# 16-head attention: the products for the row maxima placed evenly in all 13 steps of a unit

## The diff under test

The pairs are placed by a plan: in each of the 13 steps one pair stands behind the third score and one, in steps 1, 4, 6, 8, 11 and 13 two, behind the values. Steps 1 to 9 run 22 pairs of the next unit, steps 10 to 13 ten of the unit after next. The turned maxima go to the second of the two PSUM buffers, and VectorE splits them behind the first reduction of the unit after; so the wait for the split moves from pair 0 to pair 1. The pieces of the inversion of the sums stand at other places between the reductions.

```diff
--- before.py
+++ after.py
@@ -337,10 +337,14 @@
     SCALE = 1.0 / float(D) ** 0.5
     UNITS = B * G
     NLOAD = 2 * len(Q_PART) + 2 * MAX_PARTS
-    INVERT_IN, INVERT_AT = 3, 15
-    EARLY, EARLY_AT = 10, 42
-    MAX_SPREAD = 38
-    TURN_AT = MAX_SPREAD // HG + 1
+    INVERT_IN, INVERT_AT = 3, (16, 17, 21)
+    TURN_AT = 10
+    LEAD = HG - 1
+    THREE = (1, 4, 6, 8, 11, 13)
+    NJ = len(max_jobs)
+    EARLY = sum(2 + (kt in THREE) for kt in range(TURN_AT, KT + 1))
+    order = iter([*range(EARLY, NJ), *range(EARLY)])
+    plan = {kt: ([next(order)], [next(order) for _ in range(1 + (kt in THREE))]) for kt in range(1, KT + 1)}
     with Stage(nc, "at") as st:
         ks, qs = st.sb("ks", [STACK, SLOTS, HG, KEYS], BF16), st.sb("qs", [STACK, SLOTS, HG, S], BF16)
         kh, qh = st.sb("kh", [P, SLOTS, HG // 2, KEYS], BF16), st.sb("qh", [P, SLOTS, HG // 2, S], BF16)
@@ -359,6 +363,7 @@
         v_wide, v_dense_used, v_ones = sem("at_v_wide"), sem("at_v_dense_used"), sem("at_v_ones")
         s_mm, expd, pv = sem("at_scores"), sem("at_exp"), sem("at_pv")
         m_mm, m_red, m_all, m_turned, m_parts, m_in = (sem(f"at_max_{n}") for n in ("mm", "red", "all", "turned", "parts", "in"))
+        turned_at = ps_m[0:HG * QT, 1, 0, 0:P]
         own, acc_out, o_ready, o_stored, ones, inverted = (
             sem(f"at_{n}") for n in ("own", "acc_out", "o_ready", "o_stored", "ones", "inverted"))
 
@@ -432,10 +437,11 @@
                     a, w = MSPANS[c]
                     if n == 0:
                         pe.wait_ge(kq_in[g], b * 16 * NLOAD + 16 * NLOAD)
+                    if n == 1:
 
                         pe.wait_ge(m_parts, u + 1)
 
-                    pe.wait_ge(m_red, u * len(max_jobs) + n + 1)
+                    pe.wait_ge(m_red, u * NJ + n + 1)
                     nc.tensor.matmul(ps_m[:, n % MBANKS, 0, 0:w], qs[0:MAX_ROWS, g, 2 * p, q * P:q * P + P],
                                      ks[0:MAX_ROWS, g, 2 * p, a:a + w], start=True, stop=True)
                     nc.tensor.matmul(ps_m[:, n % MBANKS, 1, 0:w], qh[MAX_ROWS:2 * MAX_ROWS, g, p, q * P:q * P + P],
@@ -444,7 +450,7 @@
                 def turn_max(u):
 
                     pe.wait_ge(m_all, u + 1)
-                    nc.tensor.transpose(ps_m[0:HG * QT, 0, 0, 0:P], nmax[:, :], t["ident"][:, :]).then_inc(m_turned, 1)
+                    nc.tensor.transpose(turned_at, nmax[:, :], t["ident"][:, :]).then_inc(m_turned, 1)
 
                 def scores(u, g, n):
                     kt, j = n // HG, n % HG
@@ -476,25 +482,24 @@
 
                     u = b * G + g
                     nxt, over = ((b, x) if x < G else (b + 1, x - G) if b is not last else None for x in (g + 1, g + 2))
-                    done, early = EARLY, 0
+                    def maxima(jobs, kt):
+
+                        ahead, v = (nxt, u + 1) if kt < TURN_AT else (over, u + 2)
+                        for n in jobs:
+                            if ahead is not None:
+                                max_product(ahead[0], ahead[1], v, n)
+
                     for kt in range(1, KT + 1):
                         if kt == KT and nxt is not None:
                             pe.wait_ge(ones, nxt[1] + 1)
                             pe.wait_ge(m_in, u * 48 + 97)
                         for j in range(HG):
-                            tile = HG * (kt - 1) + j + 1
+                            if j == LEAD:
+                                maxima(plan[kt][0], kt)
                             if kt < KT:
                                 scores(u, g, kt * HG + j)
                             elif nxt is not None:
                                 scores(u + 1, nxt[1], j)
-                            todo = min(len(max_jobs), EARLY - (EARLY - len(max_jobs)) * tile // MAX_SPREAD)
-                            while nxt is not None and done < todo:
-                                max_product(nxt[0], nxt[1], u + 1, done)
-                                done += 1
-                            todo = max(0, EARLY * (tile - EARLY_AT) // (NST - EARLY_AT))
-                            while over is not None and early < todo:
-                                max_product(over[0], over[1], u + 2, early)
-                                early += 1
                         if nxt is not None and kt == TURN_AT:
                             turn_max(u + 1)
                         if kt == 1:
@@ -503,12 +508,14 @@
                             pe.wait_ge(acc_out, u + 1)
                         for j in range(HG):
                             values(u, g, (kt - 1) * HG + j)
+                        maxima(plan[kt][1], kt)
 
                 last = B - 1
-                for n in range(len(max_jobs)):
+                for n in range(NJ):
                     max_product(0, 0, 0, n)
+                max_product(0, 1, 1, 0)
                 turn_max(0)
-                for n in range(EARLY):
+                for n in range(1, EARLY):
                     max_product(0, 1, 1, n)
                 first_scores(0, 0)
                 with pe.Fori(0, last) as b:
@@ -568,35 +575,43 @@
                     else:
                         nc.vector.transpose(den[:, :], inv[:, :].unsqueeze(2).broadcast_to([P, S // 32, 32])).then_inc(inverted, 1)
 
-                def maxima(u, me, behind=None):
+                def split(u, me):
+
+                    dve.wait_ge(m_turned, u + 1)
+
+                    dve.wait_ge(m_in, u * 48 + 1)
+                    me.then(nc.vector.tensor_copy(mpart[:, 0, :], turned_at))
+                    me.then(nc.vector.tensor_tensor(mrest[:, 0, :], turned_at, mpart[:, 0, :], ALU.subtract))
+                    me.then(nc.vector.tensor_copy(mpart[:, 1, :], mrest[:, 0, :]))
+                    nc.vector.tensor_tensor(mpart[:, 2, :], mrest[:, 0, :], mpart[:, 1, :], ALU.subtract).then_inc(m_parts, 1)
+
+                def maxima(u, me, before=None, behind=None):
 
                     for n, (p, q, c) in enumerate(max_jobs):
-                        if behind is not None and INVERT_AT <= n < INVERT_AT + 4 * INVERT_IN and (n - INVERT_AT) % 4 == 0:
-                            invert(behind, me, (n - INVERT_AT) // 4)
-                        dve.wait_ge(m_mm, u * len(max_jobs) + n + 1)
+                        if behind is not None and n in INVERT_AT:
+                            invert(behind, me, INVERT_AT.index(n))
+                        if n == 0 and before is not None:
+                            dve.wait_ge(m_all, before + 1)
+                        dve.wait_ge(m_mm, u * NJ + n + 1)
                         nc.vector.tensor_reduce(pmax[:, 2 * p:2 * p + 2, q, c:c + 1], ps_m[:, n % MBANKS, :, 0:MSPANS[c][1]],
                                                 AX.X, ALU.max).then_inc(m_red, 1)
-                    dve.wait_ge(m_red, (u + 1) * len(max_jobs) + MBANKS)
+                        if n == 0 and before is not None:
+                            split(before, me)
+                    dve.wait_ge(m_red, (u + 1) * NJ + MBANKS)
 
                     nc.vector.tensor_reduce(nmax[:, :], pmax[:, :, :, :].rearrange("p j q c -> p (j q) c"), AX.X, ALU.max, negate=True).then_inc(m_all, 1)
-                    dve.wait_ge(m_turned, u + 1)
-
-                    dve.wait_ge(m_in, u * 48 + 1)
-                    me.then(nc.vector.tensor_copy(mpart[:, 0, :], ps_m[0:HG * QT, 0, 0, 0:P]))
-                    me.then(nc.vector.tensor_tensor(mrest[:, 0, :], ps_m[0:HG * QT, 0, 0, 0:P], mpart[:, 0, :], ALU.subtract))
-                    me.then(nc.vector.tensor_copy(mpart[:, 1, :], mrest[:, 0, :]))
-                    nc.vector.tensor_tensor(mpart[:, 2, :], mrest[:, 0, :], mpart[:, 1, :], ALU.subtract).then_inc(m_parts, 1)
 
 
                 OWN_MAX, OWN = 3, 3 + 2
-                for u in range(2):
-                    maxima(u, Own(dve, own, u, OWN_MAX))
+                maxima(0, Own(dve, own))
+                maxima(1, Own(dve, own), 0)
                 with dve.Fori(1, UNITS - 1) as u:
                     me = Own(dve, own, u, OWN)
-                    me.n = 2 * OWN_MAX - OWN
-                    maxima(u + 1, me, u - 1)
+                    me.n = OWN_MAX - OWN
+                    maxima(u + 1, me, u, u - 1)
                 me = Own(dve, own, UNITS - 1, OWN)
-                me.n = 2 * OWN_MAX - OWN
+                me.n = OWN_MAX - OWN
+                split(UNITS - 1, me)
                 for u in range(UNITS - 2, UNITS):
                     for piece in range(INVERT_IN):
                         invert(u, me, piece)
```

## What the kernel has to compute

```
def _L0_xattn_ref(values, keys, query, Wv, Wk, Wq, Wo, bo):
    EMBED_DIM = 256
    NUM_HEADS = 16
    HEAD_DIM = EMBED_DIM // NUM_HEADS
    N = query.shape[0]
    H, Dh = (NUM_HEADS, HEAD_DIM)
    v = (values @ Wv.T).reshape(N, -1, H, Dh)
    k = (keys @ Wk.T).reshape(N, -1, H, Dh)
    q = (query @ Wq.T).reshape(N, -1, H, Dh)
    energy = jnp.einsum('nqhd,nkhd->nhqk', q, k)
    attn = jax.nn.softmax(energy / jnp.sqrt(jnp.float32(EMBED_DIM)), axis=3)
    out = jnp.einsum('nhql,nlhd->nqhd', attn, v).reshape(N, -1, H * Dh)
    return out @ Wo.T + bo
...
x = x + jnp.tanh(g_xattn[0]) * _L0_xattn_ref(ctx_1024, ctx_1024, _layernorm(x, axis=-1), ...)
```

## Where the time went without the edit

| what | before |
|---|---|
| median time | 3782.14 us |
| the profiled execution: time, span | 3779.93 us, 3778.3 us |
| TensorE busy | 3467.6 us (92%) |
| VectorE busy | 2495.0 us (66%) |
| ScalarE busy | 1560.8 us (41%) |
| mean granted TensorE clock | 0.957 |
| L577, VectorE's reduction of a pair | 1024 times, mean 988 ns |
| L531, the exponentials | 1664 times, mean 598 ns |

### One profiled run, no edit

The page is one execution under the profiler, slowest core; times in us unless marked ns, Lnnn a source line. Parts: engine busy times, 40 slices in busy tenths (PEclk is TensorE's granted clock), DMA queues, the critical chain, the costliest instruction groups (busy, mean ns, idle before and its releaser), DMA issues. The chain is left out here.

```text
span 3778.3 us, 67015 instructions
## 1 busy us (share of the span) xinstructions
PE 3467.6 (92%) x21900; PEld 2037.8 (54%) x21900; DVE 2495.0 (66%) x5808; ACT 1560.8 (41%) x2718; POOL 226.7 (6%) x251
## 2 busy tenths in 40 slices
PE   8958999999999999867986999995999999999999
PEld 5631222222222222256873454544889888888898
DVE  4538877888788788461103344435888888888885
ACT  4525766767667677711221222211222222223221
POOL 0022000000000000020000000000000000000000
PEclk9978999999999999978997999996999999999999
DMA  5676445446445444051112122213000000000000
GB/s 218 229 210 96 61 68 79 60 66 81 60 69 72 67 63 57 5 189 48 38 51 78 46 91 64 64 40 147 9 12 10 11 12 10 11 10 11 12 10 9
DMA packets 144210, 240.30 MB, mean 64 GB/s; under 512 B 22808, under 2 KB 100224, under 8 KB 143488
## 3 DMA queue, kind: packets, MB, share of 16 engines
q1 hardware_dynamic: 134768, 220.67, 26.9%
q0 software_dynamic: 4608, 12.59, 1.0%
q10 hardware_dynamic: 4624, 4.46, 0.3%
HBM read 170.38 MB, written 66.86 MB: 63 GB/s over the span
## 5 line engine op out<-in xcount | busy, mean ns | idle before, releaser
L577 DVE TENSOR_REDUCE at_pmax<-at_psm 128x2 f32<-128x800 f32 (+1 forms) x1024 | 965.5, 988 | 257.9 <-PE at_psm L441 248.3
L531 ACT ACTIVATE at_pr<-at_pss 128x512 f32<-128x512 f32 (+1 forms) x1664 | 906.5, 598 | 332.8 <-PE at_pss L455 330.2
L455 PE MATMUL at_pss<-at_qs,at_ks 99*128 99x512 bf16 (+1 forms) x1664 | 584.4, 395 | 26.6 <-issue 19.5
L1632 PE MATMUL mt_psd<-mt_xl,mt_key_in 128*128 128x128 f32 x4096 | 492.0, 279 | 0.0
L1632 PEld LDWEIGHTS mt_psd<-mt_xl,mt_key_in 128*128 128x128 f32 x4096 | 470.6, 193 | 1.4
L463 PE MATMUL at_pso<-at_pr,at_vw 128*32 128x512 f32 (+1 forms) x3328 | 450.7, 613 | 0.0
L1658 PE MATMUL mt_psu<-mt_key_out,mt_g 128*128 128x256 f32 x2048 | 447.4, 379 | 1.3 <-DVE mt_g L1880 1.3
L455 PEld LDWEIGHTS at_pss<-at_qs,at_ks 99*128 99x128 bf16 (+1 forms) x1664 | 136.2, 98 | 560.9 <-ACT at_pr L531 408.2
L439 PE MATMUL at_psm<-at_ks,at_qs 64*128 64x400 bf16 (+1 forms) x1024 | 359.5, 351 | 75.4 <-DMA at_qs<-q_dram 35.7
L1658 PEld LDWEIGHTS mt_psu<-mt_key_out,mt_g 128*128 128x128 f32 x2048 | 386.7, 190 | 52.6 <-DVE mt_g L1880 1.4
L441 PE MATMUL at_psm<-at_kh,at_qh 64*128 64x400 bf16 (+1 forms) x1024 | 359.3, 351 | 0.0
(11 more groups left out here) (222 smaller groups left out, 3777.9 us busy)
## 6 DMA issues: line engine op xcount, KB each, us to landing
at_ks<-k_dram SPq DMA_DIRECT2D x192, 200.1 KB, 6.3
k_dram<-pj_kp SPq DMA_DIRECT2D x24, 800.5 KB, 5.4
v_dram<-pj_v SPq DMA_DIRECT2D x8, 1664.0 KB, 8.7
at_vd<-v_dram SPq DMA_DIRECT2D x32, 416.0 KB, 9.7
pj_ctx<-ctxT SPq DMA_DIRECT2D x8, 1601.0 KB, 11.3
at_kh<-k_dram SPq DMA_DIRECT2D x128, 100.1 KB, 5.4
aw_ctxT<-ctxT SPq DMA_DIRECT2D x8, 1601.0 KB, 7.1
at_qs<-q_dram SPq DMA_DIRECT2D x192, 64.0 KB, 6.5
```

The lines of the kernel that those rows point to most:

```text
L455: nc.tensor.matmul(ps_s[0:r, (NST * g + n) % SBANKS, :], ks[:, g, j, kt * P:kt * P + r], qs[:, g, j, :], start=True, stop=True).then_inc(s ...
L531: nc.scalar.activation(pr[0:r, (NST * g + n) % PRING, :], ps_s[0:r, (NST * g + n) % SBANKS, :], ACT.Exp, scale=SCALE).then_inc(expd, 1)
L577: nc.vector.tensor_reduce(pmax[:, 2 * p:2 * p + 2, q, c:c + 1], ps_m[:, n % MBANKS, :, 0:MSPANS[c][1]], AX.X, ALU.max).then_inc(m_red, 1)
L1632: ins = nc.tensor.matmul(ps_d[:, j % 2, y * P:y * P + P], key_in[:, k, j * YB + y, :], xl[:, s, k, :], start=k == 0, stop=k == KC - 1)
```

## Forecast, written ahead of the run

With at most three pairs per step, TensorE's serial sequence should set nearly every step. Steps 10 to 13 fall from 13.83 to 12.6 us, 1.2 less per unit, 37 us over some 31 units: 3745 us, range 3705 to 3785.

## Measured

Change in run time: -0.48%.

The changed kernel took 3764.71 us, the median of 6 runs (3757.12 to 3766.73), against 3782.58 us before (3776.29 to 3784.13). The ratio is 0.9952, with a 95% interval of 0.994 to 0.9964: about 18 us, or half a per cent, were gained. 37 us had been forecast. The profiled execution has a span of 3755.3 us, at the low end of these runs, and a mean granted clock of 0.958, as before (0.957).

What follows compares the result with a forecast made beforehand.

Steps and rivals of the forecast that it cites:

- steps 11 to 13: Attention steps behind the turning step: forecast to take about 8.6 us together after the change, against 10.62 before.
- the two steps of three pairs: Attention steps with three pairs: scores, values and pairs in TensorE's serial sequence were forecast to take 2.95 us each.
- the price of the two-pair step: Attention steps with two pairs: TensorE's serial sequence was forecast to set them at 2.7 us each.
- the turning step: Attention step that transposes negated maxima: forecast to lengthen from 3.21 to near 4.0 us, its second pair waiting for the split.
- steps 1 to 9: First nine attention steps of a unit: forecast to stay about where they were, set by TensorE's serial sequence.
- the reversal that the forecast named: Bunched pairs with two buffers delay next first scores: 0.15 us in 13 steps, 60 us, near 3805; chance of slower 0.15.
- this chain: Before the second pair at step 10: negated maxima, transposition, one 0.92 us reduction, then four small operations taking 1.16 us.
- The multiplier of 31 units: Whole kernel: 1.2 us less per unit over some 31 units was forecast to gain 37 us.

## Afterwards

### Why the gain was half of what was forecast

The forecast was 3745 us, the measurement 3764.71. The direction and the source of the gain were right: the two steps with four pairs, which VectorE's reductions had set at 3.94 us each, are gone, and steps 11 to 13 came to 8.68 us where 8.6 were forecast. That this sum came so close is partly luck: the two steps of three pairs, put at 2.95 us, took 2.90 and 2.91, and the one of two, put at 2.7, took 2.87. The evenness is the main cause of the gain. The kernel before with its pairs spread evenly by two numbers, and nothing else of the change, took 3748.92 us, a ratio of 0.9909, more than the whole change brought.

**The step that failed** was the price of the two-pair step. It was put at 2.7 us from TensorE's own sequence, on the ground that no step has more than 2.8 us of reductions and that this sequence "should set nearly every step". Five of the six two-pair steps outside the turning step (step 10, where the negated maxima are transposed and split) took 2.83 to 2.88 us. They are the ones that stand behind a three-pair step. The two pairs bunched behind the values of such a step fill both buffers 0.18 us apart, VectorE needs about 0.92 us for each, and the next step's pair behind the third score comes too soon: it started 0.99 us behind the first score, where an undisturbed one starts at 0.76. Step 1, a three-pair step behind another, waits in the same way and took 3.06 us where the other five took 2.90 or 2.91. With the reductions cut to half their length all six two-pair steps took 2.73 to 2.76 us and step 1 2.90, though ScalarE had the same work. With reductions of full length but the pairs spread one by one, with no bunch, the two-pair steps took 2.73 as well. So steps 1 to 9, forecast to stay about where they were, went from 25.49 to 25.93 us (25.25 with the short reductions). An average of 33.0 us of VectorE in a unit of 38.8 hid this: what counts is when a pair arrives, with two buffers between. A form of the reversal that the forecast named, in which bunched pairs with only two buffers hold up the next step's first score by 0.15 us in each of 13 steps, did come, but behind the third score and at 0.10 to 0.16 us in six steps.

**The turning step was named and undersized.** The forecast had it near 4.0 us, since one reduction stands ahead of the split; it took 4.20. It is the largest single loss: the same step took 3.21 us before. The forecast named the items of this chain and didn't add them up. In the trace they are 1.13 us until the negated maxima begin, 0.60 until the reduction begins, of which VectorE stands idle for 0.37, 0.91 until the split, 1.14 for the split and 0.42 until the next step. With the split put back ahead of that reduction, and nothing else, the step took 3.46 us, the unit 38.06 in place of 38.81, and the kernel 3735.63 us, 29 us below the changed kernel by the medians.

**The sum.** Of the 1.23 us per unit that the forecast's figures give (steps 10 to 13 at 13.83 us before and 12.6 after), 0.44 went in steps 1 to 9, 0.20 in the turning step and 0.08 in steps 11 to 13; 0.51 is left, which is what the trace shows (39.32 to 38.81). The multiplier of 31 units was too plain as well. 23 of the intervals in the trace are ordinary and give 11 us. Six hold a turn of the loop over batches, and these fell by 1.43 us each, 0.9 more than an ordinary unit. These 0.9 us, over 5 us in all, weren't forecast, so that part of the measured gain is luck, and its cause wasn't tested.

The Trainium skill, on the page Perfetto Trace Analysis, section Optimization Strategy, says that where the most contended engine changes over time, interleaving the regimes can gain. The trace agrees: the four-pair steps were VectorE's, the sparse ones TensorE's, and spreading the pairs by two numbers alone took 1.08 us from a unit of 39.32. The same section advises to find the gaps on the engine and the semaphore behind each; the 1.23 us gap before the turning step's second pair is one that led to the cause.

### What to carry to other kernels

When work for a second engine is spread evenly, price each step not by busy totals but by when its items arrive and when their buffer comes free: two items issued back to back into two buffers stalled the third here by 0.10 to 0.16 us, although the second engine is idle a seventh of the time. Where a small chain of operations gates the first engine, put it ahead of bulk work on the second one, as the order on that engine alone was worth 29 us here. And judge a change by its parts: spreading the same work by two numbers did better than the whole rearrangement, until its one costly part, the order of split and reduction, was put back.

### What the runs showed of the hardware

The two pairs of a bunch start 0.18 us apart (850.08 and 850.26), while a pair alone between scores costs more. From the kernel before with its pairs spread evenly by two numbers, a score, a pair and the next score, with no wait between:

```profile
833.15 0.39 PE L455 MATMUL at_pss<-at_qs,at_ks 99*128 99x512 bf16 x1
833.48 0.34 PE L439 MATMUL at_psm<-at_ks,at_qs 64*128 64x401 bf16 x1
...
833.75 0.39 PE L455 MATMUL at_pss<-at_qs,at_ks 99*128 99x512 bf16 x1
```

The pair starts 0.33 us behind the score and the score 0.27 behind the pair; most scores start 0.22 or 0.23 us behind a score. In that kernel most three-pair steps took 3.03 us, and in the changed one, with two pairs behind the values, 2.90. So a change between scores and pairs costs TensorE about 0.1 us. The Trainium skill, page TensorEngine Tiling (Array Packing), section Key Properties, says that a change of tiling mode drains TensorE. The trace agrees in direction, with 0.13 us saved per three-pair step; that a drain is the cause wasn't tested. The waits behind a bunch, 0.10 to 0.16 us, take about as much back.

At a turn of the batch loop TensorE idles for about 3 us (2.98 to 3.60 over the six turns of each kernel), with no releaser that the profile shows, and the granted clock is at its lower level for much or most of the next step. The first scores behind one turn after the change, and then three stretches around it (us, busy time of PE, PEld, DVE, ACT and POOL, granted clock, DMA share and GB/s):

```profile
798.36 1.46 PE L461 MATMUL at_pss<-at_qs,at_ks 99*128 99x512 bf16 x3 [3.33 <-issue]
```

```profile
794.50:797.50 3.00, 0.52 (x8) 0.11 (x4) 1.89 (x2) 0.70 (x2) 0.88 (x1) 0.81 0.33 75
797.50:803.00 5.50, 4.64 (x18) 0.90 (x18) 0.99 (x1) 2.17 (x4) 0.00 (x0) 0.50 0.67 132
803.00:806.00 3.00, 2.92 (x20) 0.66 (x16) 2.79 (x3) 2.06 (x4) 0.00 (x0) 0.97 1.09 155
```

The clock falls within the idle time to 0.50, which is 1.2 of 2.4 GHz, and step 1 takes 4.95 us in place of 3.06. A loop interval is longer than an ordinary one by 5.86 us before the change and by 4.93 after it.

VectorE's reduction over half the elements took 0.57 us in the mean where the full one takes 0.99. An estimate from these two, if the rest goes by the number of elements: about 0.16 us of each doesn't shrink with its length (0.57 less the 0.41 that half the elements cost).
